# An attention layer with residual and layer norm on eight cores: another head, values in larger chunks, masks packed in pairs, casts and end steps moved between engines

## The edit

- Head: x is loaded through two queues (SyncE's and ScalarE's). ScalarE copies h' out of PSUM four tiles at a time, 528 elements, instead of two. The targets of the second pass's two heads are no longer spread by TensorE and copied from PSUM, but turned, stored to DRAM and loaded back broadcast. The matmuls of zeros ahead of the head go, and those behind it become 46 (12 before). Eight early signs instead of six.
- Values are made eight tiles at a time (1,056 elements), in three buffers of eight instead of six of four.
- Packs of the units 8 to 59 are made for two units at once (26 instead of 52); masks have ten buffers instead of seven.
- In the last seven of the eight chunks of the second pass the cast to the high part is a casting transfer issued by GpSimd; the bias is added to the residual by GpSimd.
- Compares and signs are shared out anew: VectorE has one compare a unit, and ScalarE three signs, in units 4 to 9 and in the first 14 of the second pass.
- The first pass's sums are copied out of PSUM by ScalarE alone; its ending steps go to every other unit, and its separate moments go.
- In the end of the second pass GpSimd weighs, adds and adds the residual for the first three groups; for the last two VectorE's steps are fused; four groups instead of three are normalized on ScalarE.

```diff
-    NMASK = 7
-    EDGE = [1, 4]
+    NMASK = 10
+    PAIRED = range(8, 60, 2)
+    EDGE = [2, 4]
...
-    CU = CH // UT
+    VT = 8
+    VCHUNKS = TILES // VT
+    VU = VT // UT
...
-    NV = 6
+    NV = 3
+    CAST_FROM = VCHUNKS + 1
...
+    X_SCALAR = (3, 5, 7, 9)
...
-    EARLY_SIGNS = ((9, 0), (12, 0), (15, 1), (18, 1), (22, 2), (26, 2))
-    FIRST_PACK = 12
...
+    CLOSE_TO = 9
...
-    SUMS_AT = 1
-    EARLY_SIGNED = 3
-    FIRST_ENDS = 8
+    SUMS_AT = 3
+    HIGH_AT = 2
+    EARLY_SIGNED = 4
+    FIRST_ENDS = 7
...
-    VECTOR_OUT = (2, 5)
-    WARM = 28
-    WA_WARM = 8
-    KEEP_WARM = 12
+    KEEP_WARM = (14, 6, 26)
...
-        return PAIRS[:1] if k > 4 and k % 3 == 1 else PAIRS[:2]
+        if k < EARLY_UNITS:
+            return PAIRS[:2]
+        if k < 10:
+            return PAIRS[:1]
+        if k < UNITS:
+            return PAIRS[:2] if k % 3 else PAIRS[:1]
+        return PAIRS[:2] if k >= UNITS + 14 and k % 3 else PAIRS[:1]
...
-                sp.dma_start(x_all[:, starts[i]:starts[i + 1]], xT[:, starts[i]:starts[i + 1]]).then_inc(x_loaded[i], 16)
+                if i not in X_SCALAR:
+                    sp.dma_start(x_all[:, starts[i]:starts[i + 1]], xT[:, starts[i]:starts[i + 1]]).then_inc(x_loaded[i], 16)
+            sp.wait_ge(drows_copied, 1)
+            sp.dma_start(d_spread, d_rows[:, :]).then_inc(drows_stored, 16)
+            sp.wait_ge(drows_stored, 16)
+            sp.wait_ge(a_loaded[SPREAD_AT], 16)
+            sp.dma_start(d_bc[:, HP:HEADS, :], d_spread.rearrange("(h b) p -> h (b p)", h=HEADS)[HP:HEADS, :]
+                         .partition_broadcast(P)).then_inc(dbc_loaded, 16)
...
-            zero_products(WARM, 1)
...
+            pe.wait_ge(dbc_scalar, 2 * HP)
+            zero_products(KEEP_WARM[0], 1)
+            pe.wait_ge(drows_copied, 1)
             pe.wait_ge(mx_ready, 1)
             nc.tensor.transpose(ps[0:MAXIMA, 0, 0:P], mx[:, :], ident[:, :]).then_inc(mxT_ready, 1)
-            spread_target(5, 3)
+            zero_products(KEEP_WARM[1], 2)
             pe.wait_ge(diag_ready, 1)
             nc.tensor.matmul(ps[:, 1, 0:MAXIMA], ones[:, :], mx_diag[:, :], start=True, stop=True).then_inc(mxa_ready, 1)
-            pe.wait_ge(h_copied, 2 * CHUNKS)
-            spread_target(6, 6)
-            spread_target(7, 7)
-            zero_products(KEEP_WARM, 0)
+            zero_products(KEEP_WARM[2], 2)
...
-                pe.wait_ge(masks_ready, k + 1)
+                elif k == FIRST_UNITS or k % VU == 0:
+                    pe.wait_ge(lo_ready, k // VU + 1)
+                pe.wait_ge(masks_ready, masks_up_to(k))
...
+            for i in X_SCALAR:
+                act.dma_start(x_all[:, starts[i]:starts[i + 1]], xT[:, starts[i]:starts[i + 1]]).then_inc(x_loaded[i], 16)
...
-            for n in range(2 * CHUNKS):
-                act.wait_ge(h_ready, n + 1)
...
+            for c in range(CHUNKS):
+                if c < OWN // PIECE:
+                    copy_target(0, c)
+                act.wait_ge(h_ready, c + 1)
+                b0 = HBANK + 2 * c % HBANKS
...
+                nc.scalar.copy(hp[:, :, CH * c * RW:CH * (c + 1) * RW].rearrange("p s (b t w) -> p b t s w", b=2, t=2),
+                               tiles[:, :, :, 0:ROW].rearrange("p b t (s w) -> p b t s w", s=PASSES)).then_inc(h_copied, 1)
...
+                if c == TURN_AT:
+                    act.wait_ge(drows_ready, 1)
+                    nc.scalar.copy(d_rows[:, :], ps[0:HEADS * BLKS, 0, 0:P]).then_inc(drows_copied, 1)
...
-                elif k % CU == 0 and k // CU + 1 < PASSES * CHUNKS:
-                    high_parts(k // CU + 1)
+                    high_parts(1)
+                elif k % VU == HIGH_AT and k // VU + 1 < CAST_FROM:
+                    high_parts(k // VU + 1)
...
             def pack_unit(k):
+                paired = k // 2 * 2 in PAIRED
                 if k < UNITS:
                     dve.wait_ge(a_loaded[k], 16)
+                if paired and k % 2 == 0:
+                    return
                 dve.wait_ge(compared, k + 1)
                 dve.wait_ge(signs_ready, k + 1)
-                flags = mask_words[:, k % NMASK, :, :]
-                adj_words = adj_unit(k % UNITS).rearrange("p j m -> p (j m)").bitcast(I32)
+                units = 2 if paired else 1
+                u = (k + 1 - units) % UNITS
+                w0 = 0 if paired else k % 2 * UNIT_WORDS
+                flags = mask_words[:, k % NMASK // 2, :, w0:w0 + units * UNIT_WORDS]
+                halves, v = (adj_low, u) if u < ADJ_HALF else (adj_high, u - ADJ_HALF)
+                adj_words = halves[:, v:v + units, :, :].rearrange("p u j m -> p (u j m)").bitcast(I32)
                 nc.vector.scalar_tensor_tensor(flags, flags, SIGN_SHIFT,
-                                               adj_words.unsqueeze(1).to_broadcast([P, HP, UT * OWN // 4]),
+                                               adj_words.unsqueeze(1).to_broadcast([P, HP, units * UNIT_WORDS]),
                                                ALU.logical_shift_right, ALU.bitwise_and).then_inc(masks_ready, 1)
...
             def low_parts(n):
-                dve.wait_ge(hi_ready, n)
-                nc.vector.tensor_tensor(vals[:, n % NV, :, 1, :],
-                                        fbuf[:, n % NF, :, :, :].rearrange("p (t h) k v -> p t (h k v)", t=CH),
-                                        vals[:, n % NV, :, 0, :], ALU.subtract).then_inc(lo_ready, 1)
+                if n < CAST_FROM:
+                    dve.wait_ge(hi_ready, n + 1)
+                else:
+                    dve.wait_ge(hi_cast, 16 * (n - CAST_FROM + 1))
...
-            for k in range(2, TOTAL):
-                compare_unit(k + LEAD)
...
+            for k in range(5, TOTAL):
+                if k <= CLOSE_TO:
+                    compare_unit(k + 1)
+                if k >= CLOSE_TO:
+                    compare_unit(k + LEAD)
...
-                if k == BIAS_AT:
-                    dve.wait_ge(bias_loaded, 16)
-                    dve.wait_ge(res_loaded, 16)
-                    nc.vector.tensor_tensor(x_res[:, :, :], x_res[:, :, :], bias_bc[:, :].unsqueeze(1).to_broadcast([P, BLKS, FEAT]),
-                                            ALU.add).then_inc(res_biased, 1)
-                n = (k + 1) // CU
-                if (k + 1) % CU == 0 and n < PASSES * CHUNKS:
+                n = (k + 1) // VU
+                if (k + 1) % VU == 0 and n < PASSES * VCHUNKS:
                     low_parts(n)
-                    if n + 1 < PASSES * CHUNKS:
+                    if n + 1 < PASSES * VCHUNKS:
                         product(n + 1)
                 pack_unit(k)
-                if k == UNITS + SUMS_AT:
-                    for b in VECTOR_OUT:
-                        dve.wait_ge(sums_done, b + 1)
-                        nc.vector.tensor_copy(raw[:, b, :, :], block_sums(b)).then_inc(vector_sums_out, 1)
-                if 0 <= k - UNITS - ENDS_AT < FIRST_ENDS:
-                    end_first_pass(k - UNITS - ENDS_AT)
+                at, odd = divmod(k - UNITS - ENDS_AT, 2)
+                if not odd and 0 <= at < FIRST_ENDS:
+                    end_first_pass(at)
...
+            def weigh_and_add(e):
+                own = own_of(e)
+                b = own.start
+                after_step(e)
+                for h in range(HP):
+                    last = nc.vector.scalar_tensor_tensor(totals(own)[:, 0, h, :], totals(own)[:, 0, h, :],
+                                                          w_m[:, (PASSES - 1) * HP + h, b:b + 1], masked(own, 1)[:, 0, h, :],
+                                                          ALU.mult, ALU.add)
                 step(e, last)
 
-            def weigh(e):
-                own = own_of(e)
+            def divide_and_add(e):
+                own = own_of(e)
+                b = own.start
                 after_step(e)
-                step(e, nc.vector.tensor_tensor(totals(own), totals(own), weights_of(own, PASSES - 1), ALU.mult))
-
-            def add_masked(e):
+                for h in range(HP):
+                    cols = slice(LAST.start + h * FO, LAST.start + (h + 1) * FO)
+                    last = nc.vector.scalar_tensor_tensor(y[:, b, cols], totals(own)[:, 0, h, 0:FO], rden[:, b, h:h + 1],
+                                                          x_res[:, b, cols], ALU.mult, ALU.add)
+                step(e, last)
...
+            def sums(e):
+                add_parts(e)
+                subtract_masked(e)
+
+            def quotient(e):
+                dve.wait_ge(pool_weighed, e + 1)
+                invert(e)
+                divide(e)
+
+            def spread_of(e):
+                if e < HELPED:
+                    dve.wait_ge(pool_residual, e + 1)
+                moments(e)
+                variance(e)
+                add_eps(e)
+
+            def single(e):
+                weigh_and_add(e)
+                invert(e)
+                divide_and_add(e)
```

(88 more changed lines are left out.)

299 lines of the change are left out of this document (139 added, 160 removed).

## The program it belongs to

```python
def gat(x, adj, weight, att_src, att_dst, bias):     # heads 4, f_out 32
    h_prime = (x @ weight.T).reshape(n, heads, f_out)
    alpha_src = jnp.sum(h_prime * att_src, axis=-1)
    alpha_dst = jnp.sum(h_prime * att_dst, axis=-1)
    C = alpha_src[None, :, :] + alpha_dst[:, None, :]
    adj_t = adj.T[..., None]
    tau = adj_t * jnp.exp(jnp.maximum(0.2 * C, C))
    att_weights = tau / jnp.sum(tau, axis=1, keepdims=True)
    z = jnp.einsum('mnh,nhf->mhf', adj_t * att_weights, h_prime)
    return z.reshape(n, heads * f_out) + bias

out = layernorm(x + gat(x, adj, ...))                # x (8192, 128), adj (8192, 8192) of zeros and ones
```

## The kernel as it stood

| | before |
|---|---|
| time, median of 3 runs | 261.34 us |
| the 3 runs | 255.83, 261.34, 263.68 us |
| span of the profiled execution, slowest core | 251.2 us |
| spans of the eight cores | 249.0 to 251.2 us |
| TensorE matmuls busy | 219.0 us (87%), 3,301 matmuls |
| VectorE busy | 225.7 us (90%) |
| ScalarE busy | 195.9 us (78%) |
| GpSimd busy | 24.7 us (10%) |
| chain of waits, by engine | VectorE 70%, issue 11%, ScalarE 7%, TensorE 5%, DMA 3% |
| same, by line | compares (L515) 23%, packs (L526) 23%, low parts (L618) 7%, products (L624) 6%, signs (L381) 6% |

### Profiler output for the unedited kernel

How to read it: one execution, slowest core, us unless ns; L and a number is a source line. 1 busy time by engine, 2 the same in 40 slices (tenths; PEclk the granted TensorE clock), 3 DMA queues, 4 the chain that set the end, 5 groups by cost and what they waited for, 6 DMA issues and landing times.

```text
span 251.2 us, 7489 instructions; the slowest of 8 cores (249.0 to 251.2 us)
## 1 busy us (share of the span) xinstructions
PE 219.0 (87%) x3301; PEld 207.8 (83%) x3301; DVE 225.7 (90%) x380; ACT 195.9 (78%) x248; POOL 24.7 (10%) x50
## 2 busy tenths in 40 slices
PE   8698899797999999999996998998999999949700
PEld 8458749797999999999996998997899999939600
DVE  3537989999999999999999999999999999984764
ACT  2419967687999999999999988779899999962410
POOL 2027708500000000000000000000000000000110
PEclk9959999999999999999999999999999999988965
DMA  6999999999999999999400000000000000000010
GB/s 153 255 325 97 86 91 88 86 80 90 85 83 89 83 87 80 80 86 86 43 1 3 4 3 0 3 3 4 0 3 3 3 0 3 3 0 3 25 42 21
DMA packets 8656, 14.31 MB, mean 57 GB/s; under 512 B 944, under 2 KB 3248, under 8 KB 8624
## 3 DMA queue, kind: packets, MB, share of 16 engines
q0 software_dynamic: 4608, 8.39, 41.2%
q1 hardware_dynamic: 3872, 5.31, 7.8%
q10 hardware_dynamic: 144, 0.13, 0.1%
HBM read 38.47 MB, written 0.52 MB: 155 GB/s over the span
## 4 chain that ended last, share of the span: by engine, by line
DVE 70%; issue 11%; ACT 7%; PE 5%; DMA 3%; POOL 1%; SPq 0%; POOLq 0%; DVEq 0%; ACTq 0%
DVE mask L515 23%; DVE mask L526 23%; DVE vals L618 7%; DVE fbuf L624 6%; ACT mask L381 6%; DMA x_all<-in_xT 3%; PE ps L287 2%; PE ps L274 2%; ACT hp L395 1%; POOL rstd L843 1%; DVE x_top L538 1%; DVE hp L727 1%; PE ps L347 1%; DVE hp L733 1%; DVE stats L767 1%
## 5 line engine op out<-in xcount | busy, mean ns | idle before, releaser
L347 PE MATMUL ps<-vals,mask 128*128 128x132 f16 x2048 | 185.2, 220 | 0.0
L347 PEld LDWEIGHTS ps<-vals,mask 128*128 128x128 fp8e4 x2048 | 159.7, 96 | 0.0
L381 ACT ACTIVATE mask<-d_bc,s_all 128x1024 fp8e4<-128x1024 f32 x147 | 157.2, 1140 | 0.0
L343 PE MATMUL ps<-vals,adj_low 128*128 128x132 f16 x512 | 91.6, 221 | 6.4 <-DVE mask L526 6.2
L343 PE MATMUL ps<-vals,x_all 128*128 128x132 f16 x512 | 92.3, 223 | 3.4 <-DVE mask L526 3.4
L515 DVE TENSOR_SCALAR mask<-d_bc,neg_s 128x1024 fp8e4<-128x1024 f32 x109 | 79.1, 765 | 0.0
L343 PEld LDWEIGHTS ps<-vals,adj_low 128*128 128x128 fp8e4 x512 | 48.7, 95 | 8.5 <-DVE mask L526 6.4
L343 PEld LDWEIGHTS ps<-vals,x_all 128*128 128x128 fp8e4 x512 | 49.1, 96 | 4.9 <-DVE mask L526 4.1
L526 DVE SCALAR_TENSOR_TENSOR mask<-mask,x_all 128x1024 int32<-128x1024 int32 x32 | 39.6, 1242 | 0.3 <-ACT mask L381 0.3
L526 DVE SCALAR_TENSOR_TENSOR mask<-mask,adj_low 128x1024 int32<-128x1024 int32 x32 | 39.5, 1234 | 0.0
L420 ACT CAST vals<-fbuf 128x528 f16<-128x528 f32 x31 | 19.5, 629 | 16.7 <-DVE fbuf L624 16.7
(11 more groups left out here) (88 smaller groups left out, 75.1 us busy)
## 6 DMA issues: line engine op xcount, KB each, us to landing
adj_low<-in_adj POOLq DMA_DIRECT2D x16, 256.0 KB, 29.9
x_all<-in_adj POOLq DMA_DIRECT2D x16, 256.0 KB, 63.0
x_all<-in_xT SPq DMA_DIRECT2D x6, 512.0 KB, 10.0
x_all<-in_xT SPq DMA_DIRECT2D x4, 256.0 KB, 7.8
x_res<-in_x_own SPq DMA_DIRECT2D x1, 512.0 KB, 36.1
out<-y SPq DMA_DIRECT2D x3, 128.0 KB, 2.1
w_in<-in_weights ACTq DMA_DIRECT2D x1, 128.0 KB, 2.5
out<-y SPq DMA_DIRECT2D x2, 64.0 KB, 1.6
```

What stands on the lines that cost most here:

```text
L343: nc.tensor.matmul(ps[:, b, HP * 2 * PW:SETS * 2 * PW].rearrange("p (l h v) -> p l h v", l=2, h=HP), adj_unit(u)[:, j, m], v.rearrange("p ...
L347: last = nc.tensor.matmul(ps[:, b, h * 2 * PW:(h + 1) * 2 * PW].rearrange("p (l w) -> p l w", l=2), mask8[:, k % NMASK, h, j, m], v[:, :, ...
L381: return nc.scalar.activation(mask8[:, k % NMASK, h, j, :], d_bc[:, i * HP + h, :], ACT.Sign, bias=s_all[:, at:at + 1], saturate=False)
```

## Measured

Change in run time: -4.8%.

The changed kernel took 243.75 us (median of 4 runs, 243.09 to 244.12), the kernel before 258.58 us beside it (4 runs, 255.2 to 263.68). The ratio of the undisturbed runs is 0.9515, with a 95% interval of 0.946 to 0.957. Two of the four runs of before, 261.34 and 263.68 us, are of a second, slower group that the ratio leaves out, so its denominator is about 256 us (243.75 / 0.9515), and the gain about 12 us. The profiled execution took 244.12 us, with a span of 242.3 us on its slowest core, for 251.2 us before.

The account below looks back on a forecast made before the run. The prediction took VectorE's compares and packs as the main chain of waits, with ScalarE next. Savings of 6 us (second pass), 1 (first), 2 (head) and 2 (end) sum to 11 us, giving 250.5 us, between 244 and 260 us.

Parts of the forecast that it names:

- The bound: Both passes: three engines about equally loaded in the first, waits mostly through VectorE's compares and packs, ScalarE the next limit.
- The second pass, forecast at 6 us less: Second pass: 6 of the 9 us that VectorE's relief can bring back are counted as won.
- The ceiling: Second pass: 65 ns a matmul against 59 ns in the first, so 6 ns on 1,536 matmuls, 9 us, can come back.
- The first pass, forecast at 1 us less: First pass: 1 us of gain counted from VectorE's relief.
- merged values: VectorE's products and low parts: some 31 merged away, each saving a fixed part of about 0.14 us, 4.3 us.
- paired packs: VectorE's packs: 26 merged away, saving 3.6 us if their fixed part is like that of the values.
- nine or ten compares: VectorE's compares: nine or ten go to ScalarE, with ten more signs of 1.14 us there in the second pass.
- this wait: TensorE waits for two units at once behind paired packs; part of the strongest way to no gain, at 262 us.
- Ten signs more and fourteen casts fewer: ScalarE, second pass: 11.4 us of signs added, 8.8 us of casts given up, fitting into 6 us idle in 50.
- The head, forecast at 2 us less: Ahead of the products: halving 32 ScalarE copies pays for two more early signs, three copies of targets go; 2 us.
- the end, forecast at 2 us less: End, 11.2 us from 240 us on with VectorE busy in half: 2 us saved in the last groups.
- the fused steps: End: fused steps of the last groups should save 2 us.

## Afterwards

### Why the prediction was right in its direction, and where its steps missed

It gave 250.5 us against 261.34 us, 4.1% less; the ratio measured is 4.9% less, and the time, 243.75 us, lies just under the low end of the range, 244 us. Its 11 us were taken off 261.34 us, where the ratio measured rests on about 256 us for the kernel before. Stage lengths below are medians over the eight cores of a profiled execution.

**The main cause.** The kernel went from about 256 us to 243.75 us mainly because VectorE's list of work in the second pass got shorter. Before, VectorE was busy 225.7 us and held 70% of the chain of waits; after, 206.8 us and 34%. With the values made four tiles at a time, a pack for each unit, and the compares shared out as before, all three put back into the changed kernel, it took 253.49 us, the second pass went from 92.7 us back to 100.7 us (before: 103.9 us), and VectorE held 63% of the chain. No single part does it: put back alone, none lengthened the second pass by more than 3.6 us. The 3.2 us between 100.7 and 103.9 us are not taken apart.

**The bound.** The prediction said that TensorE, VectorE and ScalarE were about equally loaded in the first pass, that VectorE held up the second, and that ScalarE would become the next limit. The first two were right. The third was right in part: from 139 to 170 us the chain of the changed kernel is 30 signs of ScalarE in a row, 31.25 us, and ScalarE is busy for all of 150 to 200 us. But TensorE lost only 3.1 us in the whole second pass, and with ten of the signs given back to VectorE as compares the pass got longer, 96.3 us. So the second pass is now within some 3 us of what TensorE needs for its own matmuls, whatever the other engines do.

**The second pass, forecast at 6 us less: it was 11.2 us.** The ceiling was mis-sized. The sum took 65 ns a matmul from the stretch of 150 to 200 us and 59 ns from the first pass, and counted 6 ns on 1,536 matmuls, 9 us, of which it took 6. The 59 ns were right: where TensorE waits for nobody, its matmuls start every 58.9 ns in the kernel before. The 65 ns were too little, for the stretch leaves out the two ends of the pass. Over all of it TensorE took 67.6 ns a matmul (103.9 us for 1,536) and lost 12.8 us. On the core profiled it waited 2.01 us at the opening for VectorE to copy the first pass's sums out of PSUM, and 1.87, 0.70 and 0.64 us for packs in the last units, with the granted clock at 0.50 and 0.65 in the 4 us from 224 us on. In the changed kernel 3.1 us are lost, 9.7 us fewer. Another 1.3 us came from a term that the prediction did not have: the matmuls start every 58.1 ns. Why they do is open; with values, packs and compares as before they still do.

**The first pass, forecast at 1 us less: it was 5.6 us more.** This is the step that failed in its direction. The diff moves the targets of two heads from TensorE and PSUM copies to a 1 MB broadcast load, and the prediction priced only the copies saved. The adjacency loads fill the DMA engines from 20 us to 120 us (share 1.03 to 1.04), and the new load takes 12.4 us among them from 66 us on. VectorE then waited 7.5 us for adjacency where it had never waited before. Without this load the kernel took 239.17 us, and the first pass 96.2 us: 4.9 us of the first pass are the load's, of which the second gives back 1.9 us. The 0.7 us that are left are 2.0 us more lost by TensorE (6.6 us, for 4.6 us), less 1.3 us from the shorter interval between matmuls; the longest wait is one of 3.4 us for the first double pack, which stands in the run without the load too. The Trainium skill, DMA: Bandwidth & Descriptors, section Queues, rings and completion order, says that each DMA engine takes its queues' rows in turn, packet by packet. The trace agrees: the load, on SyncE's queue, moved ahead of adjacency that GpSimd had issued before 42 us, and the rate rose from 85 to 124 GB/s while the share stayed at 1.03.

**VectorE's own savings.** The prediction counted 4.3 us for merged values and 3.6 us for paired packs, from a fixed part of 0.14 us an instruction. A merged pair of values saved 0.19 us and of packs 0.15 us: products and low parts took 5.6 us less in all, and 26 pairs of packs gave 3.8 us. It counted nine or ten compares as moved to ScalarE; fourteen were (95 for 109), 9.9 us of VectorE's time. But the pairing was no gain: with a pack for each unit the second pass took 91.1 us, 1.6 us less, and TensorE waited for no pack from 150 to 200 us, where it had waited 2.4 us. That kernel took 241.93 us, 1.8 us less, though against the kernel before timed beside it the ratio is the same (0.951, for 0.952). The prediction named this wait, but only among what could undo the whole. The Trainium skill, VectorE: DVE Perf Modes, in its section on the TRN2 errata, says that an instruction whose source is SBUF pays a fixed extra latency and not a factor; the durations agree, with 430 ns for 264 elements, 721 for 528 and 1,255 for 1,056.

**ScalarE.** Ten signs more and fourteen casts fewer were counted as 2.6 us more work for it. The transfers that take the casts proved dispensable: with every cast back on ScalarE the kernel took 242.69 us, 1.1 us less, though its second pass was 2.2 us longer. Such a difference between times of different occasions is no gain; that nothing was lost is what it shows.

**The head, forecast at 2 us less, gave 1.0 us, and the end, forecast at 2 us less, 3.2 us.** In the timeline of the end before, the last sum was there at 236.9 us; VectorE began the third group at 237.3 us, 0.5 us behind it, and the two single groups at 241.6 and 245.1 us. After, with the last sum at 231.4 us, it began the third group at 229.3 us, 2.1 us ahead of it, and the single ones at 232.5 and 235.6 us:

```profile
229.32 0.56 DVE L764 TENSOR_TENSOR hp<-ps,hp 128x396 f32<-128x396 f32 x1
...
232.46 0.35 DVE L764 TENSOR_TENSOR hp<-ps,hp 128x198 f32<-128x198 f32 x1
...
235.64 0.36 DVE L764 TENSOR_TENSOR hp<-ps,hp 128x198 f32<-128x198 f32 x1
...
238.85 0.35 DVE L878 TENSOR_SCALAR y<-y,mv,rstd 128x128 f32<-128x128 f32 x1 [0.67 <-POOL rstd L947]
```

From a group's start to its last step is 3.2 us in the last group, for 3.2 us before (245.10 to 248.33 us): the fused steps saved nothing there. So the step that the prediction priced, the fused steps, gave nothing. The gain lies in the lead-in, 1.1 us from the last sum to the first single group, for 4.7 us: GpSimd took part of the first three groups, and VectorE was no longer behind. How much is due to either was not taken apart.

**The sum.** The terms forecast were -2, -1, -6 and -2 us; the spans show -1.0, +5.6, -11.2 and -3.2 us. That is 9.8 us less, and about 12 by the times. The total of 11 us was near because two large errors had opposite signs, which is luck.

### What to carry to other kernels

Measure what a bound engine loses over the whole stage, not in a stretch from its middle: here the stretch gave 65 ns a matmul and the pass 67.6 ns, and what it left out was 4 us. Take the floor from instructions of one kind in a stretch in which the engine waits for nobody: 58.1 ns a matmul here, while a stretch with 13 one-column matmuls among 270 seems to give 55.6 ns. Such a floor also says when to stop: the second pass, at 92.7 us, has 3.1 us left to win, and the first, at 101.1 us, has 11.5 us. When a step is moved from an engine to a transfer, look at how full the DMA engines are in that stretch and what is waited for in the queues; here 1 MB among loads that filled them cost the first pass 4.9 us. Undo relief of one engine as a group as well as part by part, for between two engines near balance single parts can look worthless or harmful: in the second pass 3.6, 2.9 and -1.6 us singly, and 8.0 us together. And time the reference beside every run: from one occasion to the next the same kernel moved by 1 to 2 us here, as much as the smaller effects.

### What the runs showed of the hardware that was not expected

- The DMA engines are full at very different rates: 85 GB/s with the adjacency loads alone (which turn 4-byte into 1-byte elements), 124 GB/s with the broadcast load among them, both at a share of 1.03.
- A short idle stretch of TensorE cost it more than itself. Windows of the changed kernel, columns as before:

```profile
60.00:62.00 2.00, 0.00 (x0) 0.00 (x0) 1.31 (x1) 2.00 (x3) 0.00 (x0) 1.00 1.02 87
62.00:64.00 2.00, 0.88 (x16) 0.91 (x17) 2.00 (x4) 2.00 (x3) 0.00 (x0) 1.00 1.08 88
64.00:66.00 2.00, 2.00 (x26) 2.00 (x24) 2.00 (x3) 2.00 (x4) 0.00 (x0) 0.62 1.04 79
66.00:68.00 2.00, 2.00 (x22) 2.00 (x21) 2.00 (x3) 2.00 (x3) 0.00 (x0) 0.53 1.05 86
68.00:70.00 2.00, 2.00 (x38) 2.00 (x36) 2.00 (x2) 2.00 (x3) 0.00 (x0) 1.00 0.96 82
```

TensorE waited 3.46 us for a double pack, and just after it the granted clock fell to 0.62 and 0.53, near the lower of its two levels (1.2 and 2.4 GHz), with 26 and 22 matmuls in 2 us, for 38 at 1.00. That is some 28 matmuls lost, 1.6 us at 58 ns, beside the wait itself. The kernel with a pack for each unit shows the same behind its wait of 3.62 us at 130.4 us: the granted clock is 0.50 from 130 to 134 us. Behind waits of 1.23 us at 170.8 us (before) and 1.31 us at 180.0 us (changed) it stayed at 1.00.
